# Layer 0 of a four-block graph network: the weighted rows move from VectorE to GpSimd

## What was changed

In layer 0 `weighted` runs on Pool, after the gather of the query of a group three ahead. The exponentials are written to two SBUF buffers `ex0` in turn, in place of one place in PSUM; ScalarE waits for their readers of two groups before. VectorE's sum of the exponentials (`block_den`) reads `ex0`. The other layers keep their code.

```
+        ex0 = [sb(f"ex0{u}", [P, R, H]) for u in range(2)]
...
+            def weighted(g):
+                pool.wait_ge(s_exp, g + 1)
+                pool.wait_ge(s_run[g % RING], 16 * (g // RING) + 16)
+                if g >= 2:
+                    pool.wait_ge(s_sums, g - 1)
+                X = rows[g % RING][:, 0:R * TABW].rearrange("p (r c) -> p r c", c=TABW)
+                nc.gpsimd.tensor_tensor(wprod[g % 2][:, :].rearrange("p (r h c) -> p r h c", h=H, c=F), X[:, :, 0:F].unsqueeze(2).to_broadcast([P, R, H, F]),
+                                        ex0[g % 2][:, :, :].unsqueeze(3).to_broadcast([P, R, H, F]), ALU.mult).then_inc(s_wv, 1)
+
             for g in range(G):
                 if g >= 3:
                     pool.wait_ge(s_prod, g - 2)
                 pool.indirect_dma_start(
                     out=qall[:, g, :], out_offset=None, in_=D["q0"],
                     in_offset=bass.IndirectOffsetOnAxis(ap=node_q[:, g:g + 1], axis=0)).then_inc(s_query[g % RING], 16)
+                if g >= 3:
+                    weighted(g - 3)
+            for g in range(G - 3, G):
+                weighted(g)
...
-                def block_den(g):
+                def block_den(g, u=0):
                     dve.wait_ge(s_exp, a * G + g + 1)
-                    v.tensor_reduce(stat[:, 0:H], ex[:, :, :].rearrange("p r h -> p h r"), AX.X, ALU.add).then_inc(s_den, 1)
+                    v.tensor_reduce(stat[:, 0:H], (ex0[u] if l == 0 else ex)[:, :, :].rearrange("p r h -> p h r"), AX.X, ALU.add).then_inc(s_den, 1)
...
-                    block_den(g)
+                    block_den(g, u)
                     carry_den1(g - 1, 1 - u)
-                    weighted(g, u, b)
                     carry_den(g - 1, 1 - u)
                     carry_num1(g - 1, 1 - u)
                     carry_num(g - 1, 1 - u)
...
-                def exps(g):
+                def exps(g, u):
                     n = a * G + g + 1
                     act.wait_ge(s_dif, n)
-                    cp(ex[:, :, :], dif[:, :, :], ACT.Exp, scale=-1.0).then_inc(s_exp, 1)
+                    if l == 0 and not (isinstance(g, int) and g < 2):
+                        act.wait_ge(s_wv, g - 1)
+                        act.wait_ge(s_den, g - 1)
+                    cp((ex0[u] if l == 0 else ex)[:, :, :], dif[:, :, :], ACT.Exp, scale=-1.0).then_inc(s_exp, 1)
```

More of the change, by code:

```diff
@@ L1085, in less_max @@
                     v.scalar_tensor_tensor(dif[:, :, :], stat[:, H:2 * H].unsqueeze(1).to_broadcast([P, R, H]), LOW, sc_of[u][:, :, :], ALU.max, ALU.subtract).then_inc(s_dif, 1)
-                def block_den(g):
+                def block_den(g, u=0):
                     dve.wait_ge(s_exp, a * G + g + 1)
-                    v.tensor_reduce(stat[:, 0:H], ex[:, :, :].rearrange("p r h -> p h r"), AX.X, ALU.add).then_inc(s_den, 1)
+                    v.tensor_reduce(stat[:, 0:H], (ex0[u] if l == 0 else ex)[:, :, :].rearrange("p r h -> p h r"), AX.X, ALU.add).then_inc(s_den, 1)
                 def weighted(g, u, b):
-                    full = wprod[u if l == 0 else 1]
-                    if l == 0 and not (isinstance(g, int) and g < 2):
-                        dve.wait_ge(s_sums, g - 1)
+                    full = wprod[1]
                     if l == 5:
@@ L1197, in attention @@
                 block_den(0)
-                weighted(0, 0, 0)
+                if l:
+                    weighted(0, 0, 0)
                 block_sums(0, 0)
@@ L1769, in body @@
                 def body(g, u, o):
-                    exps(g)
+                    exps(g, u)
                     carries(g - 1)
@@ L1777, in attention @@
                 carry_in(0)
-                exps(0)
-                exps(1)
+                exps(0, 0)
+                exps(1, 1)
                 carries(0)
```

## What the kernel has to compute

```
def _L0_gnn_ref(h, edge_index, w, fc_w, fc_b, bias):      # 4 heads, 32 features
    hp = einsum('nf,hfo->hno', h, w)
    e = leaky_relu(a_src[:, src] + a_dst[:, dst] + fc_b[0], 0.2)
    e = exp(e - segment_max(e.T, src).T[:, src])
    att = e / segment_sum(e.T, src).T[:, src]
    msg = att[:, :, None] * hp[:, dst, :]
    agg = segment_sum(msg, src)                            # for each head
    return agg.mean(axis=0) + bias
```

## Where the time went without the edit

| what | us |
|---|---|
| time, median of 3 (8316.4 to 8320.66) | 8320.11 |
| the profiled execution's own time | 8324.37 |
| its span | 8322.6 |
| VectorE busy over the span | 6171.7 (74%) |
| TensorE (PE) busy over the span | 6256.0 (75%) |
| Pool busy over the span | 5424.1 (65%) |
| ScalarE busy over the span | 2621.9 (32%) |

### One profiled run, no edit

The page is one execution under the profiler, slowest core; times in us unless marked ns, Lnnn a source line. Parts: engine busy times, 40 slices in busy tenths (PEclk is TensorE's granted clock), DMA queues, the critical chain, the costliest instruction groups (busy, mean ns, idle before and its releaser), DMA issues.

```text
span 8322.6 us, 225758 instructions
## 1 busy us (share of the span) xinstructions
PE 6256.0 (75%) x76870; PEld 5311.6 (64%) x76870; DVE 6171.7 (74%) x21668; ACT 2621.9 (32%) x6154; POOL 5424.1 (65%) x5678
## 2 busy tenths in 40 slices
PE   3676656666775884666658999799979999577775
PEld 2566656566664663333337888698868888465664
DVE  8666655555556997777767888688868887699996
ACT  0222212222222331111114555455545555111111
POOL 1777776777772214777766777577757776577775
PEclk9555555655556885666668999899989999677776
DMA  1100020000002211111111111111111111111111
GB/s 56 56 2 2 2 14 25 16 16 16 16 17 55 49 46 49 34 34 34 34 30 27 29 29 29 25 30 29 29 25 28 29 29 26 40 32 32 32 32 31
DMA packets 500187, 242.60 MB, mean 29 GB/s; under 512 B 303195, under 2 KB 482309, under 8 KB 497140
## 3 DMA queue, kind: packets, MB, share of 16 engines
q0 software_dynamic: 181056, 98.01, 8.1%
q1 hardware_dynamic: 319064, 143.79, 7.4%
HBM read 170.60 MB, written 70.68 MB: 29 GB/s over the span
## 4 chain that ended last, share of the span: by engine, by line
POOL 26%; PE 23%; DVE 21%; issue 21%; DMA 5%; DVEq 2%; ACT 1%; SPq 1%; POOLq 0%; ACTq 0%
PE bank L1636 15%; POOL rows L641 10%; POOL d_sorted L616 8%; POOL d_slots L616 7%; DVE comb L1263 4%; DMA d_sorted<-row_st,pos_st 3%; PE bank L1514 2%; DVE comb L1287 2%; DVE conv L1103 2%; DVE window L1304 2%; DVE conv L1054 2%; PE bank L1614 1%; POOL comb L651 1%; DVE comb L1012 1%; PE bank L1626 1%
## 5 line engine op out<-in xcount | busy, mean ns | idle before, releaser
L641 POOL DMA_INDIRECT rows<-d_tab,idx_st x3567 | 3398.5, 953 | 1448.7 <-issue 1014.5
L1817 ACT ACTIVATE conv<-bank 128x512 f32<-128x512 f32 x1476 | 1395.5, 1102 | 732.8 <-PE bank L1614 731.0
L1636 PE MATMUL bank<-comb 128*128 128x160 bf16 x16740 | 1235.3, 234 | 102.2 <-DVE comb L1287 69.6
L1636 PEld LDWEIGHTS bank<-comb 128*128 128x128 bf16 x16740 | 1161.9, 98 | 151.8 <-DVE comb L1287 102.3
L616 POOL DMA_INDIRECT d_sorted<-row_st,pos_st x984 | 943.7, 959 | 339.6 <-issue 305.1
L616 POOL DMA_INDIRECT d_slots<-pay_st,pos_st x784 | 757.9, 967 | 250.6 <-issue 249.1
L1445 PE MATMUL bank<-conv 128*128 128x25 f32 x3536 | 851.0, 366 | 0.0
L1445 PEld LDWEIGHTS bank<-conv 128*128 128x128 f32 x3536 | 812.3, 299 | 0.0
L1263 DVE TENSOR_SCALAR comb<-comb,colid 128x384 bf16<-128x384 f16 x1860 | 509.5, 337 | 376.9 <-PE bank L1636 370.6
L1614 PE MATMUL bank<-fill,conv 32*128 32x64 f32 x23616 | 742.9, 273 | 0.0
L1514 PE MATMUL bank<-ident,conv 128*128 128x128 f32 x3936 | 709.2, 356 | 27.2 <-DVE conv L1103 27.2
(11 more groups left out here) (323 smaller groups left out, 11468.4 us busy)
## 6 DMA issues: line engine op xcount, KB each, us to landing
rows<-d_tab,idx_st POOLq DMA_INDIRECT x3567
comb<-d_lo SPq DMA_DIRECT2D x372, 96.0 KB
d_sorted<-comb SPq DMA_DIRECT2D x16, 1107.0 KB
rows<-d_sorted SPq DMA_DIRECT2D x123, 144.0 KB, 2.2
d_blk<-conv SPq DMA_DIRECT2D x246, 66.0 KB
d_sorted<-row_st,pos_st POOLq DMA_INDIRECT x984, 2.1
d_slots<-pay_st,pos_st POOLq DMA_INDIRECT x784, 2.1
comb<-d_lo_a SPq DMA_DIRECT2D x248, 32.0 KB
```

The costliest lines, as they stand in the source:

```text
L641: pool.indirect_dma_start(out=rows[b][:, r * f:(r + 1) * f], out_offset=None, in_=D[f"tab{l}"], in_offset=bass.IndirectOffsetOnAxis(ap=idx ...
L1636: last = mm(spread_x[:, j, :, :], oh[:, k, j * P:(j + 1) * P], xparts[:, part, :, :].rearrange("p (a k) f -> p k a f", k=LO)[:, k, :, :], ...
L1817: last = cp(view[:, i, :, :, :], bank[4 + i][:, :].rearrange("p (j b k) -> p j b k", j=R, k=16), ACT.Copy)
```

## On the chip

Slower: a run takes 1.0% more time than it did.

The changed kernel takes 8408.82 us (median of four, 8402.54 to 8413.02); the kernel before took 8320.39 us beside it (8316.4 to 8326.6). The ratio is 1.0105, with a 95% interval of 1.0089 to 1.0121: 88 us, or 1.05%, slower.

A forecast was written before the change was run, and what follows sets the result against it. VectorE was taken to bound layer 0: 3.3 us left plus nearly Pool's 1.9 us product makes 5.2 us a group, 0.7 us more, times 123 about 90 us more. Predicted 8410 us, range 8255 to 8490 us.

The forecast's parts named there:

- What bounds the stage: Layer 0: VectorE sets the pace, busy 94 us of every 100, at 4.46 us a group.
- What is saved: Layer 0: 1.20 us of product leaves VectorE's order, leaving about 3.3 us for each of 123 groups.
- Pool's product: Layer 0: product on Pool takes 1.9 us at least, 2.5 us likely; gather and product fill Pool for 3.4 us.
- the term in the sum: Layer 0: Pool's product entered at nearly 1.9 us on top of VectorE's 3.3 us a group.
- the likely size beside it: Layer 0: 2.5 us held likely for Pool's product, against 1.9 us as the least.
- The stall: Layer 0: VectorE's two-SBUF operations stand still while Pool's product reads SBUF; 5.2 us a group, about 90 us more.
- The rival: Layer 0: engines run side by side, TensorE and a loop over Pool pace; 4.0 us a group, 8265 us; faster: 0.33.
- a hoped-for 55: Layer 0: the saving if both engines run side by side, 0.45 us a group times 123, giving 8265 us.

The follow-up runs named there:

- the run without stalls: Changed kernel with next group's scores ahead of the maximum and, in layer 0, three small VectorE results in PSUM: 8298.86 us, ratio 0.9973 to the kernel before.

## Review

### Why the prediction was right: a stalled VectorE, not a slow Pool

**The main cause.** The kernel became 88 us slower (8320.39 to 8408.82 us) because Pool's product, which reads two SBUF tensors for 1.97 us in each of 123 groups, stops the first VectorE operation with two SBUF inputs that comes up behind its start, and with it all that follows in VectorE's order, until it ends. With an extra Pool product of the same size added to the kernel before, on which nothing in the stage waited, the kernel took 8506.59 us against 8322.08 us, and VectorE's clip, 0.28 us of work, lasted 1.86 us. With a Pool memset in place of that extra product it took 8328.76 us, and the clip kept 0.28 us. With the product left on Pool but the operations behind its start given one PSUM input and the scores moved ahead of it, the kernel took 8298.86 us; with the scores moved alone it took 8413.85 us. All other parts of the change, the exponentials in SBUF and ScalarE's new waits, are still in these last two. So the loss comes with the two-SBUF operations and goes with them.

**What bounds the stage: right for VectorE, but TensorE was left out.** VectorE was named as the pace (94 us busy in 100 before). In the changed kernel it is: busy 92 in 100, with the stall counted as busy, and the chain of waits, which leads from each operation back to the one that released it, gives the stretched clip and scores 19% each between 2930 and 2960 us. In the kernel before TensorE bounded many groups too. Its 16 matmuls that sum a group stand in the chain with entries like these:

```profile
2902.52 3.41 PE bank L1514 x16
...
2915.58 3.31 PE bank L1514 x16
...
2929.08 3.17 PE bank L1514 x16
```

The same 16 take 1.95 us in the next group, at 2906.92 us, where the granted clock was 1.00; at 2902.32 us, where it was 0.50, they take 3.62. Between 2600 and 3100 us TensorE has 48% of that chain and VectorE 32%. So work taken from VectorE could not come back in full.

**What is saved: right.** 1.20 us of product left VectorE's order, and about 3.3 us a group were said to remain. In the run without stalls VectorE is busy 76 us in 100 at 4.2 us a group, 3.2 us.

**Pool's product: the term in the sum held, the likely size beside it did not.** The text took 1.9 us as the least and 2.5 us as likely; it measured 1.97 us on average, 1.91 us where no VectorE operation with two SBUF inputs was under way at its start. Gather and product fill Pool for 0.98 + 1.97 = 2.95 us, not 3.4. The sum used 1.9 us. The bound came from a memset of the same number of elements at 1.88 us, read as zeros written; in fact it writes another constant, and only to every fourth element. It was close by luck, since a memset of 1024 adjacent elements took 0.95 us.

**The stall: right in kind, and near in size.** The forecast was that VectorE stands still for nearly the whole of Pool's product, 3.3 + 1.9 = 5.2 us a group and 90 us in all. Measured were 5.15 us a group, 0.69 us more than before; times 123 this is 85 us, and the whole stage grew by 88.5 us. The parts fit less well than the sum. The forecast let the stall fall on differences, clip, scores and scans. In the trace it falls on one operation a group, whichever comes up first: the scores at 1.89 us in every second group (0.17 us in the others) and the clip near 1.93 us or 1.77 us in those others. Beyond their usual lengths this is 0.79 us on the clip and 0.86 us on the scores, 1.65 us a group and not 1.9. The 5.15 us are 3.1 us of VectorE's other work, 1.65 us of stall and 0.4 us of idle time, where 0.27 us were idle before. So it is in part luck that the sum came out within 0.05 us.

This stall is what the Trainium skill states in SBUF — State Buffer, under "Who interferes with whom": a VectorE instruction with two SBUF inputs contends with a GpSimd instruction that reads SBUF, not with one that only writes. The traces agree on both halves: 1.86 us for the clip beside a Pool product, 0.28 us beside a Pool memset.

**The rival: the mechanism only in part, the size too hopeful.** Without the stall the text put a group at 4.0 us and the kernel at 8265 us, limited by TensorE and a loop over Pool. The run without stalls took 4.2 us a group and 8298.86 us. Most of its chain of waits goes from the carried maximum over `ww`, the spread, `wE` and the numerator back to the maximum, 4.10 us a turn, without Pool. Only about every eighth group does it pass Pool's gather and product and TensorE's sums; between 2600 and 3100 us Pool has 12% of it and TensorE 27%. Even without the stall, then, only 0.2 of the 1.20 us taken from VectorE came back as time, 23 us in all.

**TensorE's clock.** It does not explain the 88 us: granted 0.79 and 0.82 before, 0.81 and 0.85 after, and TensorE has only 10% of the chain of waits of the changed kernel. In the run without stalls it was granted 0.95, against 0.81 and 0.82 in the run with the scores moved alone. How much of the 115 us between these two runs the clock gave is not separated. The clip alone accounts for most of it: from the one run to the other its part of the chain fell from 19% to 4%, by 0.8 of the 0.93 us a group.

### What to carry to other kernels

Before work goes from VectorE to Pool, look for VectorE operations that will run beside it with both inputs in SBUF: one of them is enough for a Pool product that reads SBUF to hold VectorE's whole order nearly until the product ends, here 1.65 us for 1.2 us saved. If the product must be on Pool, give the VectorE operations behind its start one PSUM input and put those that can't have one ahead of it; that turned a loss of 88 us into a gain of 23 us. Before the saving is counted, look in the chain of waits for what bounds the stage next: here TensorE and the loop of the carried maximum left 23 us of a hoped-for 55. A small operation that takes 0.17 us in one group and 1.89 us in the next is the sign to look for, since a stalled VectorE is shown as busy.

### What was not expected of the hardware

A Pool memset of 1024 adjacent fp32 elements in each partition took 0.95 us, while one that writes every fourth element took 1.88 us for the same count (`fill[:, :, 0:1]` in the kernel's preparation). The contention works both ways. Between 2700 and 3000 us of the changed kernel Pool's product took 2.04 or 2.05 us in the 29 groups where the clip had begun 0.01 or 0.02 us ahead of it, and 1.91 us in the 29 others. With the clip's input in PSUM it took 1.91 us in all groups, also in the 11 between 2700 and 3000 us where the clip began 0.01 us ahead.
